# A two-layer graph network with experts: the engines that copy the transposed features and make the half-precision values in the preparation

### Which function is being tuned?

```python
def _L0_gnn_ref(features, adj, Wq, Wk):      # features = _layernorm(x)
    Qn = _cos_normalize(features @ Wq.T)
    Kn = _cos_normalize(features @ Wk.T)
    raw_att = Kn @ Qn.T
    att = softmax(where(adj > 0, raw_att, NEG) * TEMP, axis=1)
    prop_fea = att @ features
    ...
x = x + _L0_gnn_ref(_layernorm(x), adj, Wq, Wk)
x = x + _L0_ffn_ref(...)      # experts with routing weights for the whole sequence
x = x + _L1_gnn_ref(...)      # attention by one score for each node
x = x + _L1_ffn_ref(...)      # experts, top 2 for each token
```

### Which lines change?

In the first loop of `prepare`, ScalarE copies the transposed features from PSUM to `featT`, which VectorE did, as a stage with lag 1. GpSimd makes the high half-precision values, which ScalarE did, in the same stage as the other values. In a later phase two semaphores are replaced by further counts of semaphores that exist already.

```diff
-                def low_values(g, u):
+                def keep_values(g, u):
                     pool.wait_ge(feat_ready, g + 1)
                     two = bass.ds(g * 2, 2)
+                    nc.gpsimd.tensor_copy(v16[:, two, 0, 0:D - 1], pairs(feat[:, u, :, :])[:, :, 1, 0:D - 1]).then_inc(v_hi_ready, 1)
                     nc.gpsimd.tensor_copy(v32[:, two, 0:D - 1], pairs(feat[:, u, :, :])[:, :, 0, 0:D - 1])
-                    pool.wait_ge(v_hi_ready, RING + g + 1)
+                    pool.wait_ge(v_hi_ready, g + 1)
                     nc.gpsimd.tensor_tensor(v16[:, two, 1, 0:D - 1], pairs(feat[:, u, :, :])[:, :, 1, 0:D - 1],
                                             v16[:, two, 0, 0:D - 1], ALU.subtract).then_inc(v_lo_ready, 1)
...
                 def normalize(g, u):
                     dve.wait_ge(feat_turned, g + 1)
-                    dve.wait_ge(v_hi_ready, g + 1)
                     dve.wait_ge(v_lo_ready, g + 1)
...
-                def keep_turned(g, u):
-                    dve.wait_ge(feat_turned, RING + g + 1)
-                    nc.vector.tensor_copy(featT[:, u % 2, :], ps[:, u % 2, :]).then_inc(featT_ready, 1)
...
-                pipelined(dve, GROUPS, [(2, keep_turned), (0, normalize), (3, sum_squares)], slots=RING)
+                pipelined(dve, GROUPS, [(0, normalize), (3, sum_squares)], slots=RING)
...
-                def high_values(g, u):
-                    act.wait_ge(feat_ready, g + 1)
-                    nc.scalar.activation(v16[:, bass.ds(g * 2, 2), 0, 0:D - 1], pairs(feat[:, u, :, :])[:, :, 1, 0:D - 1],
-                                         ACT.Copy).then_inc(v_hi_ready, 1)
+                def keep_turned(g, u):
+                    act.wait_ge(feat_turned, RING + g + 1)
+                    nc.scalar.activation(featT[:, u % 2, :], ps[:, u % 2, :], ACT.Copy).then_inc(featT_ready, 1)
...
-                pipelined(act, GROUPS, [(0, high_values), (2, keep_products)], slots=RING)
+                pipelined(act, GROUPS, [(1, keep_turned), (2, keep_products)], slots=RING)
...
-                nc.vector.tensor_scalar(e, e, ends_all[:, 0:1], None, ALU.subtract).then_inc(e_ready, 1)
+                nc.vector.tensor_scalar(e, e, ends_all[:, 0:1], None, ALU.subtract).then_inc(ends_ready, 1)
...
-                dve.wait_ge(weight_ready, 1)
+                dve.wait_ge(exp_ready, 4)
...
-                act.wait_ge(e_ready, 1)
-                nc.scalar.activation(sb["weight"][:, :], e, ACT.Exp).then_inc(weight_ready, 1)
+                act.wait_ge(ends_ready, 3)
+                nc.scalar.activation(sb["weight"][:, :], e, ACT.Exp).then_inc(exp_ready, 1)
```

More of the change, by code:

```diff
@@ L246, in _ @@
                     .then_inc(ident_ready, 1)
-                def low_values(g, u):
+                def keep_values(g, u):
                     pool.wait_ge(feat_ready, g + 1)
                     two = bass.ds(g * 2, 2)
+                    nc.gpsimd.tensor_copy(v16[:, two, 0, 0:D - 1], pairs(feat[:, u, :, :])[:, :, 1, 0:D - 1]).then_inc(v_hi_ready, 1)
                     nc.gpsimd.tensor_copy(v32[:, two, 0:D - 1], pairs(feat[:, u, :, :])[:, :, 0, 0:D - 1])
-                    pool.wait_ge(v_hi_ready, RING + g + 1)
+                    pool.wait_ge(v_hi_ready, g + 1)
                     nc.gpsimd.tensor_tensor(v16[:, two, 1, 0:D - 1], pairs(feat[:, u, :, :])[:, :, 1, 0:D - 1],
                                             v16[:, two, 0, 0:D - 1], ALU.subtract).then_inc(v_lo_ready, 1)
-                pipelined(pool, GROUPS, [(0, low_values)], slots=RING)
+                pipelined(pool, GROUPS, [(0, keep_values)], slots=RING)
                 pool.wait_ge(norms_ready, 1)
@@ L324, in _ @@
             def _(act):
-                act.sem_inc(v_hi_ready, RING)
                 act.sem_inc(qk_squared, SLOTS)
-                def high_values(g, u):
-                    act.wait_ge(feat_ready, g + 1)
-                    nc.scalar.activation(v16[:, bass.ds(g * 2, 2), 0, 0:D - 1], pairs(feat[:, u, :, :])[:, :, 1, 0:D - 1],
-                                         ACT.Copy).then_inc(v_hi_ready, 1)
+                def keep_turned(g, u):
+                    act.wait_ge(feat_turned, RING + g + 1)
+                    nc.scalar.activation(featT[:, u % 2, :], ps[:, u % 2, :], ACT.Copy).then_inc(featT_ready, 1)
                 def keep_products(g, u):
@@ L753, in mix_and_project @@
         end_chain = sem("end_chain")
-        e_ready, weight_ready = sem("e_ready"), sem("weight_ready")
         def rows_kept(eng, g):
```

### What does the profiler show before the change?

How to read it: one execution, slowest core, us unless ns; L and a number is a source line. 1 busy time by engine, 2 the same in 40 slices (tenths; PEclk the granted TensorE clock), 3 DMA queues, 4 the chain that set the end, 5 groups by cost and what they waited for, 6 DMA issues and landing times. The chain is left out here.

```text
span 805.8 us, 11511 instructions
## 1 busy us (share of the span) xinstructions
PE 718.2 (89%) x3481; PEld 419.3 (52%) x3481; DVE 561.7 (70%) x1625; ACT 509.9 (63%) x776; POOL 180.6 (22%) x216
## 2 busy tenths in 40 slices
PE   1757999999999999999997499788999999979984
PEld 1643444444444444444443399653555566667863
DVE  7875667878787877878787637866567555555537
ACT  1645888888888888888886577943233434424331
POOL 2350000000000000000000164400353465567750
PEclk9978999999999999999999599978999999999998
DMA  5206999999998887889782400004011321243126
GB/s 137 79 0 176 303 283 267 285 259 275 279 271 229 250 248 221 255 231 266 234 245 70 145 1 1 1 0 131 18 38 36 83 75 41 64 111 101 37 67 234
DMA packets 97933, 121.91 MB, mean 151 GB/s; under 512 B 8510, under 2 KB 76355, under 8 KB 97616
## 3 DMA queue, kind: packets, MB, share of 16 engines
q1 hardware_dynamic: 93840, 113.72, 50.6%
q0 software_dynamic: 4032, 7.47, 2.8%
HBM read 87.47 MB, written 34.60 MB: 151 GB/s over the span
## 5 line engine op out<-in xcount | busy, mean ns | idle before, releaser
L567 DVE SCALAR_TENSOR_TENSOR probs<-adj,probs 128x1024 f32<-128x1024 int32 x128 | 156.8, 1225 | 82.7 <-ACT probs L540 79.3
L490 PE MATMUL ps<-x,qT 128*128 128x512 f16 x768 | 188.9, 383 | 3.2 <-PEq L212 3.2
L540 ACT ACTIVATE probs<-ps 128x1024 f32<-128x1024 f32 x128 | 131.0, 1023 | 52.0 <-PE ps L490 52.0
L551 ACT ACTIVATE mask<-probs 128x1024 fp8e4<-128x1024 f32 x128 | 134.0, 1047 | 0.0
L502 PE MATMUL ps<-probs,v 128*128 128x512 f32 x256 | 130.7, 592 | 0.0
L490 PEld LDWEIGHTS ps<-x,qT 128*128 128x128 f16 x768 | 75.7, 99 | 95.4 <-issue 6.9
L1474 PE MATMUL ps<-mask,parts 128*128 128x512 fp8e4 x512 | 118.8, 383 | 6.6 <-DVE parts L1845 6.6
L573 DVE TENSOR_TENSOR p_lo<-probs,p_hi 128x512 f16<-128x512 f32 x128 | 87.6, 685 | 0.1
L788 POOL MEMSET hT<- 128x128 f32 x1 | 0.2, 204 | 378.9 <-POOLq L443 378.9
L1474 PEld LDWEIGHTS ps<-mask,parts 128*128 128x128 f16 x512 | 49.7, 99 | 59.2 <-DVE parts L1845 8.3
L548 ACT ACTIVATE p_hi<-probs 128x512 f16<-128x512 f32 x128 | 79.6, 622 | 1.4 <-DVE probs L567 1.4
(11 more groups left out here) (309 smaller groups left out, 1007.7 us busy)
## 6 DMA issues: line engine op xcount, KB each, us to landing
adj<-in_adj SPq DMA_DIRECT2D x128, 512.0 KB, 5.0
sorted_rows_spill<-blank SPq DMA_DIRECT2D x32, 528.0 KB, 7.2
sorted_rows_spill<-blank SPq DMA_DIRECT2D x14, 330.0 KB, 9.2
mask<-sorted_rows_spill SPq DMA_DIRECT2D x35, 132.0 KB, 2.4
mask<-mixed_spill SPq DMA_DIRECT2D x7, 512.0 KB, 7.3
mask<-in_x SPq DMA_DIRECT2D x4, 512.0 KB, 5.8
feat_spill<-mask SPq DMA_DIRECT2D x8, 256.0 KB, 2.0
x_feat<-in_x SPq DMA_DIRECT2D x8, 256.0 KB, 4.5
```

What stands on the lines that cost most here:

```text
L490: ins = nc.tensor.matmul(out, qT[:, q_half, j], kT[:, c, k_half * GROUP:(k_half + 1) * GROUP], start=(n == 0), stop=(n == 2))
L540: nc.scalar.activation(probs[:, k % RING, :], ps[:, b:b + 2, :].rearrange("p b n -> p (b n)"), ACT.Exp, scale=1.0 / QK_SCALE ** 2).then_in ...
L551: nc.scalar.activation(mask[:, k * W:(k + 1) * W], probs[:, k % RING, :], ACT.Sign, saturate=False).then_inc(mask_kept, 1)
L567: nc.vector.scalar_tensor_tensor(out=probs[:, k % RING, :], in0=adj[:, k % LOADS, :], scalar=0.0, in1=probs[:, k % RING, :], op0=ALU.is_gt ...
```

### How fast was the old version?

| | before |
|---|---|
| time, median of 3 runs | 808.62 us |
| profiled execution: its own time | 807.91 us |
| its span | 805.8 us |
| TensorE busy | 718.2 us (89%) |
| VectorE busy | 561.7 us (70%) |
| ScalarE busy | 509.9 us (63%) |
| GpSimd busy | 180.6 us (22%) |
| granted TensorE clock, mean | 0.962 |

### What was expected?

VectorE bounds the first loop at about 2.95 us a group, then ScalarE at about 2.45; some 6.5 steps gain 0.5 us each, 3.2 us in all, so 808.6 - 3.2 = 805.4 us, range 804.0 to 807.3.

### Faster or slower?

The kernel needs nearly the same time, 0.4% less.

| | before | after |
|---|---|---|
| time, median of 20 runs each | 807.64 us (805.79 to 811.42) | 805.41 us (803.39 to 806.71) |
| ratio after to before | | 0.996, 95% interval 0.9951 to 0.9969 |
| profiled execution: its own time, its span | 807.91, 805.8 us | 803.43, 801.7 us |
| VectorE busy | 561.7 us | 557.3 us |
| ScalarE busy | 509.9 us | 510.4 us |

The kernel became faster by 0.4% (0.31 to 0.49%), which is 3.2 us (2.5 to 4.0). The difference of the two medians alone is 2.2 us, and that of the two traces 4.1 us. Two later series of the same two kernels gave the ratios 0.9972 and 0.9971, 2.3 us. Two things have to be explained: the loop, which gave 4.57 us at its last sum of squares, and why less than that stands in the times.

A forecast was written before the change was run, and what follows sets the result against it.

The forecast's parts named there:

- VectorE sets the pace: First loop of the preparation: VectorE's copy (0.68 us), normalisation (1.11) and reduction (1.21) run nearly back to back, 2.83 us.
- short waits: First loop before the change: waits that bring a group from VectorE's 2.83 us to about 2.95 us.
- The bound passes to ScalarE, with TensorE close behind: First loop after the change: ScalarE's step of 2.4 us sets the pace, TensorE's projections nearly as long; VectorE has 2.3.
- The size of the new step: First loop: ScalarE's 2 x 0.92 + 0.60 = 2.4 us, with handoffs between three engines about 2.45 us.
- All of the loop's gain reaches the end: Behind the first loop: later phases keep their work and begin 3.2 us earlier; the renamed semaphores move nothing.
- its loop gain: First loop: some 6.5 steps gain 0.5 us each, 3.2 us in all.
- GpSimd beside the normalisation: First loop: GpSimd's longer work may reach VectorE's next normalisation; VectorE's step grows to 2.67 us, gain falls to about 1.8.
- the warning in the forecast: First loop: the normalisation took 1.45 us in place of 1.11 early on, while GpSimd was also at work.
- The way to a slower kernel: GpSimd contention and ScalarE's longer queue eat the loop's gain, TensorE's clock returns later: near 811 us; slower by over 0.2%: 0.05.
- its last term: Attention after the loop: TensorE, differently loaded, gets its full clock back later; no separate size given.

### Why was the prediction right, and where its sum was off?

**The outcome and its cause.** The change was forecast to bring 3.2 us (805.4 us) and brought 3.2 us by the ratio (2.5 to 4.0), at 805.41 us; two later series of the same kernels gave 2.3 us. The main cause is that VectorE, which set the pace of the first loop of the preparation, no longer makes the copy of the transposed features (0.68 us, 0.59 by the starts) in each step, and ScalarE, which had room, makes it one group ahead of the projection: the step fell from 2.91 to 2.30 us, and the last of the eight sums of squares started at 39.72 us in place of 44.29. Everything behind it starts earlier by that (the attention's first matmul at 62.83 us, it was at 67.20).

**VectorE sets the pace: right, though not by its own work alone.** With only the half-precision values moved to GpSimd, VectorE's copy, normalisation and sum of squares stayed as they were and so did the step, 2.91 us. By the starts these three take 2.74 us. The rest, which the forecast put down as short waits, is a wait of 0.28 us for ScalarE's squares in every second step, and the copy is the head of what is waited for: the copy at 30.93 us, the projection at 31.66, ScalarE's two passes at 33.69 and 34.61, and the sum of squares of that group at 35.66. The change takes the copy out of both, VectorE's row and this chain of handoffs. No run tells how much each of the two gave.

**The bound passes to ScalarE, with TensorE close behind: right as far as shown.** In the changed kernel ScalarE's starts are 0.48, 0.92 and 0.90 us apart with no idle time. With GpSimd's work cut by 0.40 us a step, VectorE's normalisations went back to 1.11 us and the sums of squares still spanned 16.13 us. With only the transposed copy moved and ScalarE's half-precision copy kept, ScalarE's step was 0.30 us longer and the last sum of squares started at 41.88 us. So moving the half-precision values brings the loop nothing by itself (it still steps at 2.91 us), and about 2.2 us once the copy has been moved. With GpSimd's work cut, TensorE's projection and transposes fill 2.32 us, with no idle moment of its matmuls either. Which of the two engines would hold a loop with less work on ScalarE was not tried.

**The size of the new step: too long.** The forecast charged the copy at its printed 0.60 us and added 0.05 us for handoffs, 2.45 us in all. Back to back on ScalarE the copy takes 0.48 us from start to start, and the handoffs cost nothing, as the copy runs one group ahead: 2.30 us. With ScalarE's copy made in the same step as the projection that needs it, the handoffs are on the path and a step takes 4.51 us at full clock, and 5.5 on average, as a part of the loop then runs at half clock. The Trainium skill, "ScalarE: Activation LUTs", section "What ACT_TABLE_LOAD costs", says that ScalarE's operations overlap by about 93 ns when back to back; here it is somewhat more: a copy of 0.60 us stands 0.48 us ahead of the next operation, an overlap of 0.12. The step's gain was thus 0.61 us and not 0.50, over 7 steps 4.25 us; 0.32 us came from an earlier first sum, part of it a loop that began 0.18 us earlier. That is the 4.57 us.

**All of the loop's gain reaches the end: right for one pair of traces, not for the times.** Between the first traces of both kernels 4.1 of the 4.57 us arrive. The typical execution keeps less, because the later phases vary from execution to execution by more than what was to be measured. In another trace of the same changed kernel the loop ended 0.5 us later and the span was 3.5 us longer: 1.6 us in the attention and 2.2 us at the end, both beside stretches in which TensorE's clock was granted at half. So the agreement to 0.01 us is luck: the forecast started from 808.6 us, the median of three runs, which lies 1.0 us above the median of twenty (807.64); its loop gain was 1.4 us too small; and it said nothing of the scatter behind the loop. That this scatter makes up all of the 1.4 us is argued, not shown; with idle matmuls in TensorE's late pauses the median was 1.3 us below that of the same kernel without them, with intervals that overlap.

**GpSimd beside the normalisation: the mechanism right, its price not due.** The normalisation grew to 1.35 us, as the warning in the forecast had it, but inside VectorE's slack. With GpSimd's copy of the even tiles left out it was back at 1.11 us and the loop took as long, 16.13 us between the first and the last sum of squares. With two more copies on GpSimd it took 1.55 us and the step where they meet 2.61 us; the loop grew by 0.5 us, and the time (804.01 us) shows no loss.

**The way to a slower kernel: it did not come, but its last term is real.** The forecast named a clock that comes back later in the attention. Traces with such stretches are about 2 us longer in the attention and 2 to 3 us at the end. The version with only the values moved to GpSimd has an unchanged loop and was 0.42% slower (810.67 us); its trace loses 2.9 us in the end stretch. Why its executions are slower as a whole stays open.

### What carries over to other kernels?

In a pipelined loop, cost each engine by the distance between the starts of its operations, not by their printed durations, and then compare the sums: the loop takes the largest one only if no chain of handoffs is longer (before the change VectorE's row was 2.74 us and the step 2.91), so let a handed-over operation run a group ahead of its consumer. Check by the trace where an engine stands idle; a move off an engine that is not the limit (here the half-precision values) pays only after the limit has moved. When a change is worth a few microseconds, judge it by checkpoints in the trace as well as by the time, and take a second trace of the same kernel before you explain the difference: here two traces of one kernel lie 3.5 us apart, and three series of the same pair gave 0.4, 0.28 and 0.29%.

### What did the runs show of the hardware that I had not expected?

- The same pauses of TensorE are followed by half clock in one execution and by full clock in the next: pauses of 2.13 and 1.0 us, then a granted clock of 0.77 or 1.00 over 15 us, worth 2.0 to 3.1 us at the end. The Trainium skill, "TensorE: Matmul & The Clock Gate", section "What's actually happening", says of the start of a kernel that how many matmuls run slowly varies from run to run; the traces show such a variation for pauses in the middle too. What decides it here stays open.
- With thirteen idle matmuls in those pauses the clock was 1.00 and the end stretch 101.1 us in both traces taken, as in two of three without them. That they keep the clock up is not shown.
- Half clock did not lengthen the steady step of the preparation's second loop: 1.80 us at a granted clock of 0.53 and at 1.00.
- Two kernels whose edits lie only in the first 45 us were slower than their loops say. With the values moved alone the last sum of squares came 0.35 us earlier than before, and the time was 0.42% longer; with the transposed copy moved alone it came 2.41 us earlier, and the time was 0.07% longer. In both some 3 us or more are lost behind the loop; their traces show 2.8 and 2.9 us of it in the end stretch.
